# Routing sums read back from a DRAM scratch in place of a mask matmul, with two activation buffers and another order of the rounding

**Profiler page.** The page is one execution under the profiler, slowest core; times in us unless marked ns, Lnnn a source line. Parts: engine busy times, 40 slices in busy tenths (PEclk is TensorE's granted clock), DMA queues, the critical chain, the costliest instruction groups (busy, mean ns, idle before and its releaser), DMA issues.

```text
span 2056.6 us, 23241 instructions
## 1 busy us (share of the span) xinstructions
PE 1943.3 (94%) x9200; PEld 1612.8 (78%) x9200; DVE 793.1 (39%) x1472; ACT 500.4 (24%) x780; POOL 134.2 (7%) x254
## 2 busy tenths in 40 slices
PE   4899899999999999999999999999999999999998
PEld 3677788878878877787888878878877787888887
DVE  4345543454433444223324444333444223322222
ACT  1323431342212432111211342212432111211111
POOL 1112110010000100000001000000100000000000
PEclk9899999999999999999999999999999999999999
DMA  3677666443454534364456453454534355446553
GB/s 137 247 289 261 253 237 242 175 171 137 149 188 185 185 129 147 139 218 182 173 180 255 172 196 127 153 192 181 186 130 147 138 215 185 173 176 225 207 203 138
DMA packets 68859, 381.64 MB, mean 186 GB/s; under 512 B 8112, under 2 KB 8496, under 8 KB 41744
## 3 DMA queue, kind: packets, MB, share of 16 engines
q1 hardware_dynamic: 56416, 301.38, 40.7%
q0 software_dynamic: 12336, 78.78, 10.2%
HBM read 329.66 MB, written 50.46 MB: 185 GB/s over the span
## 4 chain that ended last, share of the span: by engine, by line
PE 88%; ACT 5%; DVE 3%; issue 2%; DMA 2%; SPq 1%; ACTq 0%; DVEq 0%
PE bank L919 25%; PE bank L921 24%; PE bank L920 24%; PE bank L1137 4%; PE bank L1149 2%; PE bank L929 1%; DMA b_all<-wgu 1%; PE bank L1072 1%; PE bank L951 1%; PE bank L950 1%; PE bank L1066 1%; ACT a_hi L394 1%; PE bank L1080 1%; PE bank L1079 1%; PE bank L973 1%
## 5 line engine op out<-in xcount | busy, mean ns | idle before, releaser
L919 PE MATMUL bank<-x_hi,wt 128*128 128x512 f32 x1408 | 565.8, 402 | 0.0
L920 PE MATMUL bank<-x_hi,wt 128*128 128x512 f32 x1408 | 556.7, 395 | 0.0
L921 PE MATMUL bank<-x_lo,wt 128*128 128x512 f32 x1408 | 555.6, 395 | 0.0
L394 ACT ACTIVATE a_hi<-act_t 128x512 fp32r<-128x512 f32 x176 | 111.1, 631 | 1018.5 <-PE bank L921 1016.8
L593 DVE TENSOR_TENSOR a_lo<-act_t,a_hi 128x512 fp32r<-128x512 f32 x176 | 121.9, 692 | 507.5 <-ACT a_hi L394 507.5
L921 PEld LDWEIGHTS bank<-x_lo,wt 128*128 128x128 f32 x1408 | 269.2, 191 | 58.9
L919 PEld LDWEIGHTS bank<-x_hi,wt 128*128 128x128 f32 x1408 | 270.5, 192 | 54.2 <-issue 1.0
L920 PEld LDWEIGHTS bank<-x_hi,wt 128*128 128x128 f32 x1408 | 270.5, 192 | 53.2
L593 DVE TENSOR_TENSOR act_t<-bank,sig 128x512 f32<-128x512 f32 x176 | 121.7, 691 | 491.0 <-PE bank L1137 488.3
L919 PE MATMUL bank<-dt,a_hi 128*128 128x512 f32 x704 | 279.3, 397 | 1.7 <-DVE a_lo L593 1.7
L921 PE MATMUL bank<-dt,a_hi 128*128 128x512 f32 x704 | 274.6, 390 | 0.0
(11 more groups left out here) (168 smaller groups left out, 1865.5 us busy)
## 6 DMA issues: line engine op xcount, KB each, us to landing
wt<-scr_w SPq DMA_DIRECT2D x154, 1216.0 KB, 5.3
dt<-scr_d SPq DMA_DIRECT2D x154, 512.0 KB, 3.8
tw<-scr_t POOLq DMA_DIRECT2D x28, 1024.0 KB, 5.2
scr_w<-wt POOLq DMA_DIRECT2D x22, 1216.0 KB, 5.2
b_all<-wgu SPq DMA_DIRECT2D x22, 512.0 KB, 7.6
scr_d<-dt POOLq DMA_DIRECT2D x22, 512.0 KB, 6.6
scr_t<-tw POOLq DMA_DIRECT2D x7, 1024.0 KB, 9.4
k_all<-wdn SPq DMA_DIRECT2D x22, 256.0 KB, 5.0
```

Source lines behind the costliest of these rows:

```text
L394: return nc.scalar.activation(dst, src, ACT.Copy)
L919: mm(dst, wh, xh, start=start, stop=False)
L920: mm(dst, wl, xh, start=False, stop=False)
L921: return mm(dst, wh, xl, start=False, stop=stop)
```

**Starting point.**

| | before |
|---|---|
| profiled execution | 2058.34 us |
| span | 2056.6 us |
| granted TensorE clock, mean | 0.982 |
| busy: TensorE, VectorE, ScalarE | 94%, 39%, 24% |
| chain that ended last, share of TensorE | 88% |
| TensorE idle by waits, 330 us to the end, all rows | 54.7 us |
| of these on lines L1149, L961, and on `a_lo` | 2.8, 2.5, 1.7 us |
| TensorE idle on L1137 for `wt`, 45 to 330 us (phase 0) | 17.5 us |
| mean DMA share, 45 to 330 us; later stretches | 0.70; 0.45 to 0.52 |

**Task.**

```python
# hidden 512, I=352, E=64 experts in G=8 groups of 8, top 8
scores = softmax(x @ gate_w.T)
w_e = top-8 of scores, others zero
flat = w_e[:, inv_map]                  # N x 8 x 8
scalar = flat.sum(-1)                   # N x 8, one sum per group
soft = softmax(where(flat == 0, -1e9, flat))
xg = x[:, None, :] + einsum('ngi,ghi->ngh', soft, mask_up_w)
g = einsum('ngh,gih->ngi', xg, gate_proj_w)
u = einsum('ngh,gih->ngi', xg, up_proj_w)
a = silu(g) * u
d = einsum('ngi,ghi->ngh', a, down_proj_w)
y = einsum('ng,ngh->nh', scalar, d)
```

**Modification.**

`scalar` is now summed on VectorE, transposed to 8 rows, stored to a DRAM scratch by ScalarE's queue, and for each step read back into `s_bc`, each row spread over the partitions of its group (256 KB). `scale`, `flatT`, the mask columns of `wt` and their staging on GpSimd go away. `a_hi` and `a_lo` have two buffers. ScalarE and VectorE do `pieces(3n + 1)` before the rounding and before the rest. `main` into `GB` waits only for the silu of the step before.

```diff
+        s_bc = sb("s_bc", [P, 2, NB])
+        a_hi = sb("a_hi", [P, 2, NB], F32R)
+        a_lo = sb("a_lo", [P, 2, NB], F32R)
...
+        def group_rows(c):
+            j, half = c // 2, c % 2
+            ends = [r for r in range(32, P, 32) if (j * P + r) % I == 0]
+            return [(half * (G // 2) + (j * P + r0) // I, r0, r1) for r0, r1 in zip([0] + ends, ends + [P])]
...
-                sp.wait_ge(s_ok, n - 1)
+                sp.wait_ge(u_ok, n - 1)
                 sp.dma_start(wt[:, half, :].bitcast(F32), scr_w[c]).then_inc(w_in[half], 16)
...
-            def stage_mask(c):
...
+                        wait(act, st_s, 16 * p)
+                        copy(scal_row[:], b[0:G, :]).then_inc(route_cp, 1)
+                        act.wait_ge(route_cp, 3 * (p + 1))
+                        act.dma_start(scr_s[p % 2], scal_row[:]).then_inc(st_s, 16)
...
+            def load_s(n):
+                p, c = n // CH, n % CH
+                if c < 2:
+                    act.wait_ge(st_s, 16 * (p + 1))
+                for g, r0, r1 in group_rows(c):
+                    act.dma_start(s_bc[r0:r1, n % 2, :], scr_s[p % 2, g, :].partition_broadcast(r1 - r0)).then_inc(s_in[n % 2], 16)
...
             def round_a(n):
                 act.wait_ge(t2_ok, n + 1)
-                wait(act, d_used, n)
-                copy(a_hi[:], act_t[:]).then_inc(a_hi_ok, 1)
+                wait(act, d_used, n - 1)
+                copy(a_hi[:, n % 2, :], act_t[:]).then_inc(a_hi_ok, 1)
...
+            load_s(0)
+            load_s(1)
             d_hi(0)
...
                     silu(n)
                     pieces(3 * n)
+                    pieces(3 * n + 1)
                     round_a(n)
-                    pieces(3 * n + 1)
+                    if n + 2 < PHASES * CH:
+                        load_s(n + 2)
                     pieces(3 * n + 2)
...
-                tt(act_t[:], GB[:], act_t[:], ALU.mult).then_inc(t2_ok, 1)
+                tt(act_t[:], s_bc[:, n % 2, :], act_t[:], ALU.mult).then_inc(t2_ok, 1)
+
+            def rest_a(n):
                 dve.wait_ge(t2_ok, n + 1)
                 dve.wait_ge(a_hi_ok, n + 1)
...
                     gate(n)
                     pieces(3 * n + 1)
+                    rest_a(n)
                     pieces(3 * n + 2)
...
-            def scale(n, p, c):
-                pe.wait_ge(sig_ok, n + 1)
-                if p == 0:
-                    pe.wait_ge(mask_ok, c + 1)
-                mm(GB[:], weights(c)[3], flatT[:, p % 2, :], start=True, stop=True).then_inc(s_ok, 1)
...
-                        pe.wait_ge(t2_ok, n)
+                        pe.wait_ge(sig_ok, n)
                         main(GB, 0, p, c)
```

More of the change, by code:

```diff
@@ L39 @@
 GW = 2 * P * KC
-W_LO, W_M, W_MASK, WW = GW, 2 * GW, 2 * GW + 2 * P, 2 * GW + 3 * P
+W_LO, W_M, WW = GW, 2 * GW, 2 * GW + 2 * P
 SLABS = 7
@@ L72, in build @@
         scr_d = nc.dram_tensor("scr_d", (CH, P, 2 * D), F32, kind="Internal").ap()
+        scr_s = nc.dram_tensor("scr_s", (2, G, NB), F32, kind="Internal").ap()
         scr_t = nc.dram_tensor("scr_t", (SLABS, P, 2 * GW), F32, kind="Internal").ap()
@@ L81, in build @@
         softT = sb("softT", [P, 2, 2, NB], F32R)
-        flatT = sb("flatT", [P, 2, NB], F32R)
-        a_hi = sb("a_hi", [P, NB], F32R)
-        a_lo = sb("a_lo", [P, NB], F32R)
+        s_bc = sb("s_bc", [P, 2, NB])
+        a_hi = sb("a_hi", [P, 2, NB], F32R)
+        a_lo = sb("a_lo", [P, 2, NB], F32R)
+        scal = sb("scal", [P, NT, G])
+        scal_row = sb("scal_row", [G, NB])
         sig = sb("sig", [P, NB])
@@ L138, in build @@
         r_a, r_b, r_c = (tb_flat[:, i * NT * E:(i + 1) * NT * E].rearrange("p (t e) -> p t e", t=NT) for i in range(3))
-        route = tb_flat[:, 3 * NT * E:3 * NT * E + NT * 3 * P].rearrange("p (t c) -> p t c", t=NT)
-        w_eT = tb_flat[0:E, 3 * NT * E + NT * 3 * P:3 * NT * E + NT * 3 * P + NB]
+        route = tb_flat[:, 3 * NT * E:3 * NT * E + NT * 2 * P].rearrange("p (t c) -> p t c", t=NT)
+        w_eT = tb_flat[0:E, 3 * NT * E + NT * 2 * P:3 * NT * E + NT * 2 * P + NB]
         e_pos, e_neg, e_rest = tb[:, 0:2, :], tb[:, 2:4, :], tb[:, 4:6, :]
@@ L160, in build @@
             sem(n) for n in ("gu_hi_ok", "gu_lo_ok", "d_hi_ok", "d_lo_ok", "t_hi_ok", "t_lo_ok"))
-        m_mm, m_raw_ok, m_top_ok, m_ok, mask_ok = (sem(n) for n in ("m_mm", "m_raw_ok", "m_top_ok", "m_ok", "mask_ok"))
+        m_mm, m_raw_ok, m_top_ok, m_ok = (sem(n) for n in ("m_mm", "m_raw_ok", "m_top_ok", "m_ok"))
+        s_in, st_s = [sem(f"s_in{i}") for i in range(2)], sem("st_s")
         pool_init, setup_hi, setup_lo, perm_ok = (sem(n) for n in ("pool_init", "setup_hi", "setup_lo", "perm_ok"))
         zero_ok = sem("zero_ok")
-        g_ok, u_ok, s_ok, d_used, sig_ok, t1_ok, t2_ok, a_hi_ok, a_lo_ok, x_ok = (
-            sem(n) for n in ("g_ok", "u_ok", "s_ok", "d_used", "sig_ok", "t1_ok", "t2_ok", "a_hi_ok", "a_lo_ok", "x_ok"))
+        g_ok, u_ok, d_used, sig_ok, t1_ok, t2_ok, a_hi_ok, a_lo_ok, x_ok = (
+            sem(n) for n in ("g_ok", "u_ok", "d_used", "sig_ok", "t1_ok", "t2_ok", "a_hi_ok", "a_lo_ok", "x_ok"))
         stats_ok, mv_ok, ve_ok, rstd_ok, xn_ok, xT_ok, x_hi_ok, x_lo_ok = (
@@ L200, in router_src, with s_fill @@
             return q_all[:] if p == phase_a(3) else xr(BLK[p])
+        def group_rows(c):
+            j, half = c // 2, c % 2
+            ends = [r for r in range(32, P, 32) if (j * P + r) % I == 0]
+            return [(half * (G // 2) + (j * P + r0) // I, r0, r1) for r0, r1 in zip([0] + ends, ends + [P])]
+        def s_fill(n):
+            return 16 * sum(len(group_rows(i % CH)) for i in range(n % 2, n + 1, 2))
         def slab_at(t, s):
@@ L299, in store @@
                 pool.wait_ge(m_ok, c + 1)
-                pool.wait_ge(mask_ok, c + 1)
                 pool.dma_start(scr_w[c], wt[:, half, :].bitcast(F32)).then_inc(st_w[half], 16)
@@ L361, in _ @@
             pool.wait_ge(zero_ok, 1)
[L362 to L366, removed]
             rstd_of(LN_R[0])
@@ L370, in _ @@
                 store_d(c)
-                if c + 2 < CH:
-                    stage_mask(c + 2)
                 if c % 2 == 1 and c // 2 - 1 in range(SLABS):
@@ L377, in _ @@
                     nc.gpsimd.memset(vtz[:], 0.0).then_inc(zero_ok, 1)
-                    pool.wait_ge(zero_ok, 4)
+                    pool.wait_ge(zero_ok, 3)
                 if c == 9:
@@ L398, in gu_hi @@
                 act.wait_ge(raw_gu_in[half], 16 * (c // 2 + 1))
-                wait(act, s_ok, c - 1)
+                wait(act, u_ok, c - 1)
                 wait(act, st_w[half], 16 * (c // 2))
@@ L416, in m_top @@
                 act.wait_ge(m_raw_ok, c + 1)
-                wait(act, s_ok, c - 1)
+                wait(act, u_ok, c - 1)
                 wait(act, st_w[c % 2], 16 * (c // 2))
-                copy(wt[:, c % 2, W_M:W_MASK], m_raw).then_inc(m_top_ok, 1)
+                copy(wt[:, c % 2, W_M:WW], m_raw).then_inc(m_top_ok, 1)
             def hi(r, i, s, b):
@@ L452, in router @@
                     if i == 0:
-                        wait(act, s_ok, (p - 1) * CH)
-                    dst = softT[:, p % 2, i, :] if i < 2 else flatT[:, p % 2, :]
-                    copy(dst, (YB[i + 1] if p == 0 else W1)[:]).then_inc(route_cp, 1)
+                        wait(act, u_ok, (p - 1) * CH)
+                    b = YB[i + 1] if p == 0 else W1
+                    if i < 2:
+                        copy(softT[:, p % 2, i, :], b[:]).then_inc(route_cp, 1)
+                    else:
+                        wait(act, st_s, 16 * p)
+                        copy(scal_row[:], b[0:G, :]).then_inc(route_cp, 1)
+                        act.wait_ge(route_cp, 3 * (p + 1))
+                        act.dma_start(scr_s[p % 2], scal_row[:]).then_inc(st_s, 16)
             def exps(t, pair):
@@ L519, in attention @@
                         if t == 0 and h == 0:
-                            act.wait_ge(zero_ok, 4)
+                            act.wait_ge(zero_ok, 3)
                         b = W0[:].rearrange("p (t c) -> p t c", t=NT)
@@ L559, in _ @@
             copy(k1v[:, :, :, 0, :], raw_k1.unsqueeze(2).broadcast_to([P, KC, 4, LOW]))
-            act.wait_ge(zero_ok, 2)
+            act.wait_ge(zero_ok, 1)
             copy(gk2_s[:], raw_k2)
@@ L631, in m_rest @@
                 rows = slice(E, E + HE)
-                tt(wt[rows, half, W_M:W_MASK], m_raw[rows, :], wt[rows, half, W_M:W_MASK].bitcast(F32),
+                tt(wt[rows, half, W_M:WW], m_raw[rows, :], wt[rows, half, W_M:WW].bitcast(F32),
                    ALU.subtract).then_inc(m_ok, 1)
@@ L700, in router @@
                     soft = r_a.rearrange("p t (h e) -> p t h e", h=2)
-                    flat = r_c.rearrange("p t (h e) -> p t h e", h=2)
                     rs = route[:, :, 0:2 * P].rearrange("p t (h c) -> p t h c", h=2)
-                    rf = route[:, :, 2 * P:3 * P].rearrange("p t (h c) -> p t h c", h=2)
```

(24 more changed lines are left out.)

**Effect.** Change in run time: -5.0%.

The changed kernel takes 1956.78 us (median of 4 runs, 1953.58 to 1958.78), against 2058.89 us for the kernel before beside it. The ratio is 0.950, 95% interval 0.9477 to 0.9523: 102 us less. The profiled execution took 1957.55 us, its span is 1955.7 us, and the granted clock is 0.985 over it (0.982 before).

What follows compares the result with a forecast made beforehand. TensorE, busy 94% of the span, bounds the kernel. 2057 less 40 (matmuls), 55 (waits), 4 (restarts), plus 5 (round trip), 4 (new waits) gives 1967, with small phase 0 waits 1965 us; range 1949 to 1988.

Steps and rivals of the forecast that it cites:

- all 54.7 us of TensorE's waits after phase 0 go: TensorE's waits on ScalarE's and VectorE's pieces vanish, hidden under `down`: 47.7 us in the main rows, 7.0 in smaller ones.
- each restart gives 0.1 to 0.2 us more, some 4 us in all: Each TensorE pipeline restart avoided, where a wait goes, saves perhaps 0.1 to 0.2 us beyond the wait, some 4 us.
- phase 0 also loses a few of the small waits: In phase 0 a few small waits go too, taking the forecast from 1967 to 1965 us.
- the removed matmuls are worth about 40 us: TensorE's list loses one matmul in each of 176 steps, at 0.23 us each, about 40 us.
- 5 us lost at the start of phase 0, and the 17.5 us that it waits for `wt` stay: In phase 0 nothing hides the sums' DRAM round trip, costing 5 us; the 17.5 us wait for `wt` is unchanged.
- The rival of the prediction: 256 KB more per step and ScalarE's issues delay weights or `s_bc` 0.6 us a step, ending near 2065 us; slower 0.02.
- The 4 us for new waits: Allowance of 4 us lost to waits that open anew once the old ones are gone.

**Why the prediction was right, and which terms were off.**

Forecast: 1965 us (1949 to 1988), faster. Measured: 1956.78 us, 102 us less than before where 92 were forecast. Direction, range and main mechanism held, but that the forecast came within 8 us is partly luck. For the order and the buffers it had 61 us (54.7 us of waits, 4 us for restarts, 2 us in phase 0), and they alone took 89.4 us. For the sums by DMA and the removed matmuls it had 31 us (40 less 5 less 4), and they are worth 10 us. One half came out 28 us too small and the other 21 us too large.

The main cause of the gain is the release of the interleaved pieces, not the matmul that was removed. ScalarE and VectorE run their lists in order. Before, the pieces of index 3n + 1 stood behind the rounding of `a_hi`, which waited until TensorE's 12 `down` matmuls had read the old value. So TensorE came out of `down` and found the copies of `scm`, `og` and the rest only beginning: 40.8 us of its waits in phases 1 to 7 were for these two. The kernel before with only two buffers and the new order, mask matmul and all, took 1967.28 us against 2056.68: 89 of the 102 us. Either of the two would nearly do: with the old order and two buffers the changed kernel took 1964.48 us, with the new order and one buffer 1965.59 us, with the old order and one buffer 2046.27 us.

The step "all 54.7 us of TensorE's waits after phase 0 go" held: with the mask matmul kept 2.0 us were left, in the changed kernel 6.0 us, of which 0.3 us belong to an old wait.

The step "each restart gives 0.1 to 0.2 us more, some 4 us in all" was mis-sized. With the mask matmul kept, phases 1 to 7 became 76.1 us shorter, 23.4 us more than the 52.7 us of waits that went. A large share of it is the clock. This is the kernel before around the output projection (timeline, start us, length us; the last bracket is idle time before it):

```profile
587.37 0.65 PE L919 MATMUL bank<-tw,og 128*128 128x512 f32 x1 [2.55 <-DVE og L593]
587.82 0.63 PE L920 MATMUL bank<-tw,og 128*128 128x512 f32 x1
588.25 0.63 PE L921 MATMUL bank<-tw,og 128*128 128x512 f32 x1
588.68 0.63 PE L919 MATMUL bank<-tw,og 128*128 128x512 f32 x1
```

After 2.55 us of idleness the starts lie 0.43 us apart instead of 0.23, until 590.8 us; the granted clock of the stretch from 587 to 591 us is 0.57, so most of it ran at 1.2 instead of 2.4 GHz. Eight matmuls at 0.2 us extra are 1.6 us on top of a wait of 2.55. The kernel before has nine such stretches of 3.4 us at a granted clock of 0.5 in phases 1 to 7, and the one with the order and the buffers alone has none there: at half the clock each costs 1.7 us, 15 us together. For the other 8 us the restarts that the prediction meant are the likely source: at each of 39 waits the last matmul ran out its 0.39 us, where another would have started after 0.23 us, an estimate of 6 us in all. So the restarts were somewhat larger than the 4 us forecast, and the clock stood in no term. Over the whole kernel the granted clock rose from 0.982 to 0.993 with the order and the buffers alone. The Trainium skill (TensorE: Matmul & The Clock Gate, Part 1) gives start to start for 512 columns as 426.7 ns at the low clock and 215.7 ns at the high one; the trace agrees at the low one and has 0.23 us at the high one.

The allowance "phase 0 also loses a few of the small waits", 2 us, was too small as well: with the order and the buffers alone phase 0 ended 14.0 us earlier. The waits for `o_all`, `softT` and `tb` there (4.8 us) were gone, and the granted clock rose from 0.93 over 269.87 us to 0.95 over 255.92 us, some 6 us more by estimate.

The step "the removed matmuls are worth about 40 us" was right for TensorE's list and wrong for the kernel. In phases 1 to 7, where TensorE sets the pace, removing them (with the sums by DMA, but the old order and one buffer) took 35.1 us. In phase 0 it cost 14.7 us. These two are from the fastest of ten runs, 2037.94 us; by their median the whole half was worth 10 us (2046.27 against 2056.68). With the new order and two buffers it was worth as much: 27.4 us won in phases 1 to 7 and 16.5 us lost in phase 0, and 1956.78 us against 1967.28. In phase 0 TensorE waits for split weights, in a ring: raw weights land, are split, free their buffer, and the next are loaded. There, 22 matmuls fewer are worth little.

The step "5 us lost at the start of phase 0, and the 17.5 us that it waits for `wt` stay" missed the larger cost. The start did cost a little: the first silu, behind the store of the sums, ran 2.5 us later (at 58.03 against 55.56 us), and TensorE waited 2.1 us for it. But the wait for `wt` rose to 29.7 us. Not the new transfers did most of this, but a side effect of what was removed. GpSimd's mask staging had waited for the landing of the weight store, and with that had kept the 1024 KB stores of slabs (parts of the attention's split weights) behind the raw weight loads. Without it these stores mostly went out 0.1 us ahead of them, and their median landing time rose from 7.7 to 10.0 us. With GpSimd's waits put back and nothing else changed, the kernel took 1935.16 us, 21.6 us less, and phase 0 ended 19.0 us earlier. With all loads of the sums but the first two left out instead, it took 1950.42 us, 6.4 us less. That the missing waits cost this is shown; that they do it through the order of store and loads is read from the traces, as the order was not changed by itself. The rival of the prediction, that 256 KB more a step would make weights late, is real but small: 5.0 us in phase 0, 3.7 us in phase 1, nothing later. (Its stated price, 0.6 us in each of 176 steps, would make 106 us and so 2071 us, not 2065.)

The 4 us for new waits came near: 3.9 us for the copy of `k2t` and 1.8 us for the first weights of phase 1.

**What to carry to other kernels.**

In an engine that runs its list in order, ask of each wait what stands behind it: one rounding that waits for a buffer held back copies that TensorE needed at once, and moving either the wait or the copies gave 81 to 82 of 89.5 us. Cost a TensorE wait with the clock behind it; here one of 2.55 us cost 1.6 us more, and nine of 39 waits were followed by the low clock. When work is removed, look for what its waits were holding back: a wait in a mask copy had kept a large store behind the loads that bound the phase, and it was worth 21.6 us to put that wait back.

**What the runs showed of the hardware that was not expected.**

- Short waits of TensorE were followed by the low clock. In phases 1 to 7 of the kernel before, the granted clock fell to 0.5 nine times, for 3.4 us each. Each time this began between 0.4 us before and 2.2 us after the end of a wait of 1.26 to 2.55 us, and matmuls of 512 columns then started 0.43 us apart instead of 0.23. Waits of the same length were not always followed by it: one of 2.55 us that ended at 1359.6 us was not.
- The landing time of loads on one engine's queue went with the time at which another engine issued a large store: the 512 KB raw loads of phase 0 landed in 10.0 us (median) where the 1024 KB slab store mostly went out 0.1 us ahead of the first of them, and in 8.0 us where it went out 1.5 to 3.9 us behind it.
